# Attention stage of a graph network: a new order of the own set's work on ScalarE and VectorE, and earlier statistics in the link sets

### What is the reference?

```python
h = jnp.maximum(_layernorm(x, axis=-1), 0.0)
x = x + _L0_gnn_ref(h, Wq, bq, Wk, bk, Wv, bv, Wo, bo, src, dst)
h = jnp.maximum(_layernorm(x, axis=-1), 0.0)
...
def _L0_gnn_ref(x, Wq, bq, Wk, bk, Wv, bv, Wo, bo, src, dst):
    q = (x @ Wq.T + bq).reshape(N, H, D)      # N = 50000, H = 8, D = 32
    k = (x @ Wk.T + bk).reshape(N, H, D)
    v = (x @ Wv.T + bv).reshape(N, H, D)
    scores = jnp.einsum('ehd,ehd->eh', q[src], k[dst]) / jnp.sqrt(jnp.float32(D))
    smax = jax.ops.segment_max(scores, dst, num_segments=N)
    e = jnp.exp(scores - smax[dst])
    ssum = jax.ops.segment_sum(e, dst, num_segments=N)
    probs = e / ssum[dst]
    out = jax.ops.segment_sum(v[src] * probs[:, :, None], dst, num_segments=N)
    return out.reshape(N, DIM) @ Wo.T + bo
```

### What was edited?

In the own set (`g.r == 0`) ScalarE takes the exponent before its second copy of own projections, and in all sets the high half of the second pair (`keep_hi(ahead, 1)`) goes ahead of the two square roots (`deviation`, `deviation2`). On VectorE the statistics of the set two on (`statistics(far)`) go first in the own set, and `keep_lo(ahead, 1)` goes ahead of `statistics2`; in link sets `statistics(far)` goes ahead of the low halves and of the last two tiles of differences. The clears of the four buffers of own rows, and the wait for them, are left out.

```diff
@@ GpSimd
             def own(quad):
-                if quad.q < 4:
-                    pool.wait_ge(xo_clear, quad.q + 1)
-                else:
+                if quad.q >= 4:
                     pool.wait_ge(x1_ready, quad.q - 3)
@@ ScalarE
                     if g.r == 0:
                         keep_own(g, 0)
-                        keep_own(g, 1)
                         if before is not None:
                             exponent(before)
+                        keep_own(g, 1)
                     elif g.r == 1 and before is not None:
...
                     if g.r == 0:
                         keep_own(g, 2)
                         keep_own(g, 3)
+                    if ahead is not None:
+                        keep_hi(ahead, 1)
                     if far is not None:
                         deviation(far)
                     if closing(g) is not None:
                         deviation2(closing(g))
-                    if ahead is not None:
-                        keep_hi(ahead, 1)
                     if far is not None:
                         normalize(far, 0)
                         normalize(far, 1)
@@ VectorE
             V = nc.vector
-            V.memset(xo[0][:], 0.0).then_inc(xo_clear, 1)
             for j in range(LX):
                 V.memset(xl[j][:], 0.0).then_inc(xl_clear, 1)
-                if 0 < j < 4:
-                    V.memset(xo[j][:], 0.0).then_inc(xo_clear, 1)
...
                     if g.r == 0:
+                        if far is not None:
+                            statistics(far)
                         if ahead is not None:
                             keep_lo(ahead, 0)
                         if before is not None:
                             weigh(before)
-                        if far is not None:
-                            statistics(far)
+                        if ahead is not None:
+                            keep_lo(ahead, 1)
                         if closing(g) is not None:
                             statistics2(closing(g))
-                        if ahead is not None:
-                            keep_lo(ahead, 1)
                     else:
                         differ(g, 0)
                         differ(g, 1)
+                        if far is not None:
+                            statistics(far)
                         if g.r == 1 and before is not None:
                             keep_o_lo(before, 0)
                             keep_o_lo(before, 1)
...
                         differ(g, 2)
                         differ(g, 3)
-                        if far is not None:
-                            statistics(far)
                         if closing(g) is not None:
                             statistics2(closing(g))
```

More of the change, by code:

```diff
@@ L794, in attend @@
         own_in, ids_in = ([own_sem(f"{n}{j}") for j in range(4)] for n in ("own_in", "ids_in"))
-        link_in, xo_clear, xl_clear = [own_sem(f"link_in{j}") for j in range(LX)], sem("xo_clear"), sem("xl_clear")
+        link_in, xl_clear = [own_sem(f"link_in{j}") for j in range(LX)], sem("xl_clear")
         stats, var, std, rs, norm, h_ready = sem("stats"), sem("var"), sem("std"), sem("rs"), sem("norm"), sem("h_ready")
```

### What did one profiled run look like?

How to read it: one execution, slowest core, us unless ns; L and a number is a source line. 1 busy time by engine, 2 the same in 40 slices (tenths; PEclk the granted TensorE clock), 3 DMA queues, 4 the chain that set the end, 5 groups by cost and what they waited for, 6 DMA issues and landing times. The chain is left out here.

```text
span 4257.1 us, 64169 instructions
## 1 busy us (share of the span) xinstructions
PE 3152.3 (74%) x21327; PEld 2902.2 (68%) x21327; DVE 2782.5 (65%) x6217; ACT 1691.9 (40%) x3450; POOL 2349.0 (55%) x2497
## 2 busy tenths in 40 slices
PE   0014688888888883777769999996798799747773
PEld 0004576677777772556569999996798799747763
DVE  8955877777777775666657777774565566445552
ACT  0002344456666663676722222222343344312321
POOL 0147754344444423555337777765773775477773
PEclk9997888999999996998989999998999899879886
DMA  0011222122222213555456666654765766455552
GB/s 10 4 20 26 60 62 63 60 66 84 90 80 81 84 58 109 206 198 201 180 181 213 206 210 209 208 198 140 199 224 175 187 222 204 157 140 183 175 172 77
DMA packets 212332, 577.00 MB, mean 136 GB/s; under 512 B 68106, under 2 KB 73279, under 8 KB 212075
## 3 DMA queue, kind: packets, MB, share of 16 engines
q1 hardware_dynamic: 114922, 356.67, 23.9%
q0 software_dynamic: 97152, 217.09, 18.2%
HBM read 319.35 MB, written 258.67 MB: 136 GB/s over the span
## 5 line engine op out<-in xcount | busy, mean ns | idle before, releaser
L2064 POOL DMA_INDIRECT link_rows<-h_rows,row_at x672 | 713.1, 1061 | 329.1 <-issue 217.9
L2152 ACT ACTIVATE link_mean<-link_sm,inv_deg 128x256 f32<-128x256 f32 x480 | 204.9, 498 | 713.2 <-DVE link_sm L2190 713.2
L1892 ACT CAST pass_hT_hi<-pass_h 128x512 fp32r<-128x512 f32 x348 | 204.7, 588 | 528.5 <-PE pass_h L1853 527.0
L855 POOL DMA_INDIRECT att_xo<-in_x,node x160 | 161.8, 1011 | 448.7 <-DVE att_x L1223 410.6
L1871 PE MATMUL pass_z<-w_hi_s,pass_hT_lo 128*128 128x256 f32 x1392 | 392.4, 282 | 0.0
L1869 PE MATMUL pass_z<-w_hi_s,pass_hT_hi 128*128 128x256 f32 x1392 | 392.2, 282 | 0.0
L1870 PE MATMUL pass_z<-w_lo_s,pass_hT_hi 128*128 128x256 f32 x1392 | 392.1, 282 | 0.0
L1909 DVE TENSOR_TENSOR pass_hT_lo<-pass_h,pass_hT_hi 128x512 fp32r<-128x512 f32 x348 | 240.1, 690 | 229.6 <-ACT pass_hT_hi L1892 229.4
L2195 DVE TENSOR_TENSOR link_hT_lo<-link_h,link_hT_hi 128x512 fp32r<-128x512 f32 x240 | 165.3, 689 | 312.5 <-ACT link_hT_hi L2161 312.5
L2107 PE MATMUL link_a<-ident,link_mean 128*128 128x128 f32 x960 | 159.4, 292 | 243.1 <-ACT link_mean L2152 243.1
L870 POOL DMA_INDIRECT src_at<-in_src,edge_at x224 | 241.2, 1077 | 108.1 <-issue 108.1
(11 more groups left out here) (406 smaller groups left out, 10846.0 us busy)
## 6 DMA issues: line engine op xcount, KB each, us to landing
link_hs<-h_rows SPq DMA_DIRECT2D x120, 512.0 KB, 4.8
h_rows<-pass_rows SPq DMA_DIRECT2D x116, 512.0 KB, 5.0
h_rows<-link_res SPq DMA_DIRECT2D x80, 512.0 KB, 3.5
x_rows<-lone_x SPq DMA_DIRECT2D x58, 512.0 KB, 2.9
h_rows<-lone_ho SPq DMA_DIRECT2D x58, 512.0 KB, 4.3
pass_rows<-h_rows SPq DMA_DIRECT2D x58, 512.0 KB, 4.3
pass_xs<-x_rows SPq DMA_DIRECT2D x58, 512.0 KB
x_rows<-att_x SPq DMA_DIRECT2D x40, 512.0 KB, 2.7
```

The source lines that it names most:

```text
L2064: G.indirect_dma_start(out=rows[s % RS][:, t, :], out_offset=None, in_=h_rows[q.k][:, :], in_offset=bass.IndirectOffsetOnAxis(ap=con["row_ ...
```

### How fast was the old version?

| | before |
|---|---|
| time, median of 3 runs | 4254.56 us (4245.89 to 4302.52) |
| the profiled execution's own time | 4258.67 us |
| span of the profile | 4257.1 us |
| busy, whole span | PE 3152.3 (74%), DVE 2782.5 (65%), POOL 2349.0 (55%), ACT 1691.9 (40%) |
| attention, 330 to 940 us (610 us) | PE 463.96, DVE 450.77, POOL 343.11, ACT 273.66 us busy; granted TensorE clock 0.87 |
| attention, 940 to 1574 us (634 us) | PE 558.42, DVE 480.85, ACT 396.66, POOL 287.22 us busy; clock 0.97 |

### Did it help?

Run time went down by 3.7%.

| | before | after |
|---|---|---|
| time, median | 4252.93 us (4 runs, 4245.89 to 4302.52) | 4104.56 us (4 runs, 4103.26 to 4110.1) |
| ratio | 1 | 0.963, 95% interval 0.9556 to 0.9703 |
| span of the profile | 4257.1 us | 4102.3 us |

The change is 148 us faster, 1.7 times the 86 us that were forecast. All but 2 us of it lies in the attention stage. The columns are window and length in us; busy us and instructions of PE, PEld, DVE, ACT and POOL; granted clock, DMA share and GB/s.

A forecast was written before the change was run, and what follows sets the result against it. TensorE was taken as the attention stage's busiest engine, not always fed; about 2.1 us net per quad over 40 quads (84 us) plus 1 to 3 us for the clears gave 4254.56 - 86 = 4168 us, range 4120 to 4215 us.

The forecast's parts named there:

- The mechanism: Own sets of the attention stage: TensorE's 3.0 us wait at the attention output's transposes goes once the cast follows the copy.
- The new wait: Link sets: statistics ahead of the attention output's low halves make TensorE wait about 0.9 us before its next transposes.
- The first step that failed: Attention stage's first half, granted clock 0.87: shorter waits may give some clock back; no time was put on it.
- the net sum of the forecast: Attention stage: 3.0 us gone less about 0.9 us of new wait, net about 2.1 us per quad, 40 quads: 84 us.
- The step that cost most: Quads with several link sets: VectorE limits there and the gain may be smaller than about 2.1 us per quad.

### Why the prediction had the way and missed the size

**The main cause.** The attention stage works through 40 quads, of which 30 have one link set (one-link quads) and 10 have more. The kernel is faster because the own set's new order on ScalarE and VectorE removes a wait of TensorE for a low half (the part of a split operand that VectorE forms from ScalarE's cast) in each quad (3.0 us in one-link quads, 2.7 us in those with two link sets), a part of a second one in quads with two link sets, and with them a part of the time that TensorE ran at a lower clock. With this order alone, the exponent and the link sets' statistics left where they were, the kernel took 4105.83 us against 4254.76 us: the whole measured gain.

**The mechanism was right.** The forecast said that the cast of a high half stood behind square roots which waited for statistics that VectorE takes behind the weighing, that TensorE waited 3.0 us for the low half made from it, and that this would go. It went from 84.6 us over 28 one-link quads to 0. Both engines' lists were needed: with only the cast moved ahead of the square roots on ScalarE the kernel took 4190.02 us; with VectorE's new order, and the cast moved ahead of the second square root alone, it took 4163.13 us. The Trainium skill (TensorE: Matmul & The Clock Gate, section "Architectural detail: the array is 16× 32×32, not 1× 128×128") says that ScalarE and VectorE take their instructions strictly in order. The trace agrees: before the change the cast began at 930.50 us, right after the second square root of 930.29, while the copy ahead of them had ended at 925.91.

**The new wait was right.** The forecast expected a new TensorE wait of 0.9 us a quad for the low half of the attention output, which now stands behind the link set's statistics on VectorE. It is 25.6 / 28 = 0.91 us. With the link sets' statistics put back and all else changed, it goes and the kernel takes 4097.31 us against 4104.56. The forecast gave no working for its size beyond the cost of those statistics (1.40 us and their aggregation), so the near hit is partly luck.

**The first step that failed: the clock, put at nothing.** In one-link quads the idle time fell by (84.6 - 25.6) / 28 = 2.1 us a quad, the net sum of the forecast. The quads became 2.86 us shorter: the other 0.75 us is TensorE's busy time, 632.28 to 611.28 us over the 28 for the same products. Of these 21 us about 17 are the granted clock, which rose from 0.97 to 1.00: with the exponent alone moved, which also gives a clock of 1.00, the products took 615.16 us. The other 4 us go with the eight transposes of the output, which now run in one piece. The forecast named the clock as something that "may give some back" and put no time on it. Over the whole stage TensorE is busy for 42.6 us less.

**The step that cost most: quads with more links.** They were given the same 2.1 us or less, because VectorE was said to limit there: 21 us at most for all ten. The time up to the tenth quad's residual add fell by 72 us. VectorE did not limit: in six two-link quads before, it was busy for 185.27 of 241.4 us, and two-link quads became 6.2 us shorter. The rows that carried the sum came from the half of the stage that has one-link quads only. In the other half TensorE had a second wait of 3.0 us a quad, for normalized rows, with the same cast in its chain; it fell to 1.5 / 6 = 0.25 us. With the own set's order alone it was 12.3 / 6 = 2.05 us, the same with the exponent moved too, and the link sets' earlier statistics took the rest. In those six quads, idle time fell from 44.2 to 18.4 us, 4.3 us a quad, and TensorE's busy time from 197.18 to 186.11, 1.85 us a quad.

**What was small.** The exponent alone, put ahead of the second copy, gave 4192.56 us, but on top of the own set's order only 8.5 us: alone it halves the wait that the order removes. The link sets' earlier statistics alone gave 4261.86 us, no difference that can be measured: 2.2 us gained in two-link quads, 1.5 us lost in the one-link ones. The clears, which the forecast put at 1 to 3 us, were not tried by themselves, but the traces show nothing gained at the start: from GpSimd's first gather of the stage to VectorE's first statistics it is 17.26 us before (328.24 to 345.50) and 17.20 us after (327.54 to 344.74). VectorE waits there for the gathered rows, 8.55 us with the clears and 12.78 us without them.

### What carries over to other kernels?

When engines work through fixed lists, look for an instruction that is ready and stands behind one that waits for another engine; its move is worth the wait that it feeds, and it may need a move on both engines to be had. Read that wait in each kind of loop body: a sum from the commonest one says nothing of the others, which here (10 of 40 quads, with the stage's start) gave 72 of the stage's 153 us. And where TensorE runs slower behind a wait, the wait costs more than its length.

### What did the runs show of the hardware?

A wait that comes back each quad can cost TensorE's clock, and not in step with its length. In one-link quads of about 22 to 27 us, waits of 0.9 and 1.6 us left the granted clock at 1.00, one of 2.0 us at 0.99. Waits of 3.0 us brought it to 0.97 in the kernel before and to 0.89 in the one with the earlier link statistics alone, where it was at its lower level of 1.2 GHz behind the wait:

```profile
1006.00:1010.00 4.00, 3.61 (x11) 3.07 (x12) 3.88 (x16) 3.41 (x7) 2.05 (x3) 0.50 0.33 100
1010.00:1014.00 4.00, 4.00 (x21) 3.42 (x20) 2.51 (x5) 2.40 (x7) 0.00 (x0) 0.72 0.40 161
```

The difference is how many of the waits it falls behind. Read in slices of half a microsecond, the clock of the kernel before fell behind every second of the 28 waits, that of the kernel with the earlier link statistics alone behind 27 of 28, and that of the kernel with only the cast moved (waits of 2.0 us) five times in 28 quads. Two successive waits of the kernel before, of 3.06 us (ended at 905.73) and 2.99 us (ended at 931.93):

```profile
907.00:910.00 3.00, 3.00 (x9) 2.42 (x8) 1.98 (x4) 3.00 (x8) 1.99 (x2) 0.50 0.30 87
932.00:935.00 3.00, 3.00 (x16) 2.54 (x17) 1.93 (x6) 2.86 (x6) 2.39 (x3) 1.00 0.35 94
```

What decides behind which waits it falls, no run here shows.

The Trainium skill (TensorE: Matmul & The Clock Gate, section "HAM oscillation — how this bites in real kernels") describes a kernel that waits in every tile and starts every tile at the lower clock. The trace with the earlier link statistics alone agrees (0.50 behind 27 of 28 waits of 3.0 us), the kernel before does so for every second wait only, and waits of 1.6 us show none of it.
